# TensorE's order within an attention step: the fourth score after the value products

## The diff under test

The fourth score of a step (j = 3) is issued at the start of the next step, directly ahead of that step's first score. The second and third scores (j = 1, 2) are issued before the value products of the step before, with the second unit of maxima between them. The turn moves from ahead of score 0 to behind the first unit of maxima, and an extra tile takes the ring place ahead of the fourth score. ScalarE takes turn and extra tile in the new order of the ring, and the copy of `PV` moves from the middle of step 1 to the end of step 0.

```diff
 def score_at(p, s, j):
-    turns = min(p, ALL_PAIRS - 1) + (p < ALL_PAIRS - 1 and s >= turn_step(p))
-    return 1 + TILES * 4 * p + 4 * s + j + turns + extras_before(p, s)
+    turns = min(p, ALL_PAIRS - 1) + (p < ALL_PAIRS - 1 and (s, j) > (turn_step(p), 0))
+    return 1 + TILES * 4 * p + 4 * s + j + turns + extras_before(p, s) + (j == 3 and (p, s) in EXTRA)
 def turn_at(p):
-    return score_at(p - 1, turn_step(p - 1), 0) - 1 if p else 0
+    return score_at(p - 1, turn_step(p - 1), 0) + 1 if p else 0
 def extra_place(p, s):
-    return score_at(p, s, 3) + 1
+    return score_at(p, s, 2) + 1
...
             def pair(p):                      # TensorE
                 for s in range(TILES):
-                    if s == turn_step(p) and p + 1 < ALL_PAIRS:
-                        turn(p + 1)
+                    if s > 0:
+                        scores(p, s - 1, 3)
+                    elif p > 0:
+                        scores(p - 1, TILES - 1, 3)
                     scores(p, s, 0)
                     units = [(p + ahead, qt, hh) for ahead, qt in due(p, s) for hh in range(2)
                              if p + ahead < ALL_PAIRS]
                     for unit in units[:1]:
                         maximum(*unit)
+                    if s == turn_step(p) and p + 1 < ALL_PAIRS:
+                        turn(p + 1)
                     scores(p, s, 1)
                     for unit in units[1:]:
                         maximum(*unit)
+                    scores(p, s, 2)
                     if s > 0:
                         values(p, s - 1)
...
             for p in range(ALL_PAIRS):
                 pair(p)
+            scores(ALL_PAIRS - 1, TILES - 1, 3)
...
             def pair(p):                      # ScalarE
                 for s in range(TILES):
-                    if s == turn_step(p) and p + 1 < ALL_PAIRS:
-                        take_turn(p + 1)
                     step = TILES * p + s
                     for j in range(4):
+                        if j == 3 and (p, s) in EXTRA:
+                            kind, g, n = EXTRA[p, s]
+                            if kind in ("t", "q", "k", "n"):
+                                act.wait_ge(ring_full, extra_place(p, s) + 1)
+                                act_extra(kind, g, n, bank(extra_place(p, s)))
                         place = score_at(p, s, j)
...
                         nc.scalar.activation(PT[:, step % PT_STEPS, j, :], bank(place), ACT.Exp).then_inc(exp_done, 1)
-                        if s == 1 and j == 1 and p:
-                            copy_out(p - 1)
...
+                        if j == 0 and s == turn_step(p) and p + 1 < ALL_PAIRS:
+                            take_turn(p + 1)
+                    if s == 0 and p:
+                        copy_out(p - 1)
```

More of the change, by code:

```diff
@@ L458, in turn, with scores @@
                   .then_inc(ring_full, 1)
-            def scores(p, s, half):
+            def scores(p, s, j):
                 i = p % BUFS
-                if s == 0 and half == 0:
+                if s == 0 and j == 0:
                     if p == 0:
@@ L466, in scores @@
                     pe.wait_ge(ld_shift[i], 64 * (p // BUFS + 1))
[L467 to L473, removed]
+                half, hh = j // 2, j % 2
+                place = score_at(p, s, j)
+                rows = slice(64 * hh, 64 * hh + CROWS + 2)
+                wait_bank(place)
+                nc.tensor.matmul(bank(place), KD[rows, i, hh, s * 128:(s + 1) * 128],
+                                 QD[rows, i, hh, half * HALF:(half + 1) * HALF],
+                                 start=True, stop=True).then_inc(ring_full, 1)
             def values(p, s):
```

## What the kernel has to compute

```
x = x + attn(layernorm(x))           # q k^T / sqrt(8), softmax, times v, times Wo
h = layernorm(x)
q = (q / |q| + query_embedding) * softplus(temperature)
h = softmax(q k^T / sqrt(8)) v       # 16 heads, 1024 x 1024 scores each
gates = softmax(h Wr + br)           # the three largest of 15 are kept
sw = softmax(h Ws + bs)
out = h * sum(gates of shared and routed, weighed by sw)
x = x + out Wp + bp
```

## Where the time went without the edit

| | before |
|---|---|
| time, median of 3 runs | 806.38 us (803.5 to 809.91) |
| profiled execution | 803.37 us, span 801.5 us |
| TensorE matmul busy | 677.4 us (85%) |
| VectorE busy | 670.4 us (84%) |
| ScalarE busy | 589.1 us (73%) |
| GpSimd busy | 149.7 us (19%) |
| granted TensorE clock, mean | 0.968 |
| chain that ended last | PE 62%, ACT 18%, DVE 11%, issue 6% |

### Profiler output for the unedited kernel

One profiled execution on the slowest core, in us unless ns is written; L12 is line 12 of the kernel. 1 busy time (PEld: TensorE's weight loads), 2 busy tenths in 40 slices (PEclk: granted clock), 3 DMA queues, 4 the chain that ended last, 5 costly groups with the idle time before them and its releaser, 6 DMA issues.

```text
span 801.5 us, 12003 instructions
## 1 busy us (share of the span) xinstructions
PE 677.4 (85%) x4400; PEld 155.5 (19%) x4400; DVE 670.4 (84%) x796; ACT 589.1 (73%) x1156; POOL 149.7 (19%) x122
## 2 busy tenths in 40 slices
PE   4579888888888889888888888888888888888873
PEld 2121111111111222211111222221111111111212
DVE  2888899898989866898899876888888989889466
ACT  4456778888888676688888666678888888888780
POOL 3373000000001228390000133744000010000000
PEclk9577999999999999999999999999999999999998
DMA  3525111111113001132112211015111311110020
GB/s 96 184 75 186 43 44 45 44 44 45 44 44 99 26 25 44 41 132 99 39 34 70 67 44 40 5 56 190 44 45 45 102 45 41 43 40 11 5 76 27
DMA packets 29068, 48.74 MB, mean 61 GB/s; under 512 B 5973, under 2 KB 10101, under 8 KB 29009
## 3 DMA queue, kind: packets, MB, share of 16 engines
q1 hardware_dynamic: 25088, 34.92, 14.1%
q0 software_dynamic: 3920, 13.04, 4.7%
HBM read 31.38 MB, written 16.11 MB: 59 GB/s over the span
## 4 chain that ended last, share of the span: by engine, by line
PE 62%; ACT 18%; DVE 11%; issue 6%; POOL 2%; DMA 1%; DVEq 0%; ACTq 0%; POOLq 0%
PE PV L487 29%; PE RG L471 20%; ACT PT L616 17%; PE MX L422 7%; DVE NM L741 6%; ACT E L642 2%; PE RG L525 2%; PE RG L522 1%; DVE stats L824 1%; PE RG L530 1%; DVE VA L798 1%; POOL ONN L1084 1%; DMA X<-x 1%; PE RG L543 1%; DVE Z L962 1%
## 5 line engine op out<-in xcount | busy, mean ns | idle before, releaser
L741 DVE TENSOR_REDUCE NM<-MX 128x1 f32<-128x1024 f32 x512 | 602.6, 1219 | 83.1 <-PE MX L422 82.1
L616 ACT ACTIVATE PT<-RG 128x512 f32<-128x512 f32 x1024 | 533.6, 603 | 135.2 <-PE RG L471 133.6
L471 PE MATMUL RG<-QD,KD 50*128 50x512 bf16 x1024 | 292.9, 389 | 70.0 <-ACT PT L616 58.7
L487 PE MATMUL PV<-PT,VA 128*9 128x512 f32 x2048 | 271.2, 602 | 11.5 <-ACT E L642 10.3
L422 PE MATMUL MX<-KD,QD 48*128 48x512 bf16 x992 | 243.5, 386 | 4.3 <-DVE NM L741 4.1
L471 PEld LDWEIGHTS RG<-QD,KD 50*128 50x128 bf16 x1024 | 72.4, 93 | 419.0 <-ACT PT L616 322.6
L1071 POOL DMA_DIRECT2D ON<-head_sums x6 | 3.3, 550 | 311.7 <-DMA head_sums<-E 174.3
L487 PEld LDWEIGHTS PV<-PT,VA 128*9 128x9 f32 x2048 | 30.5, 88 | 120.1 <-ACT PT L616 90.2
L422 PEld LDWEIGHTS MX<-KD,QD 48*128 48x128 bf16 x992 | 51.1, 95 | 10.1 <-DVE NM L741 9.8
L1020 POOL TENSOR_TENSOR RN<-N,half_neg 128x64 f32<-128x64 f32 x4 | 42.2, 10560 | 35.3 <-ACT N L664 35.3
L642 ACT COPY E<-PV 128x512 f32<-128x512 f32 x32 | 19.0, 593 | 1.9 <-PE PV L487 1.9
(11 more groups left out here) (129 smaller groups left out, 264.8 us busy)
## 6 DMA issues: line engine op xcount, KB each, us to landing
QD<-q_parts SPq DMA_DIRECT2D x128, 96.0 KB
KD<-k_parts SPq DMA_DIRECT2D x128, 96.0 KB
q_parts<-QB POOLq DMA_DIRECT2D x9, 256.0 KB, 2.9
q_parts<-QB POOLq DMA_DIRECT2D x3, 768.0 KB, 4.6
k_parts<-KB POOLq DMA_DIRECT2D x9, 256.0 KB, 5.0
k_parts<-KB POOLq DMA_DIRECT2D x3, 768.0 KB, 7.5
head_sums<-E SPq DMA_DIRECT2D x124, 18.0 KB
QD<-NB SPq DMA_DIRECT2D x128, 2.0 KB
```

Source lines behind the costliest of these rows:

```text
L471: nc.tensor.matmul(bank(place), KD[rows, i, hh, s * 128:(s + 1) * 128], QD[rows, i, hh, half * HALF:(half + 1) * HALF], start=True, stop=T ...
L487: last = nc.tensor.matmul(PV[32 * g:32 * g + VROW, :], VA[:, p, v:v + VROW], PT[:, step % PT_STEPS, j, :], start=(s == 0), stop=(s == TILE ...
L616: nc.scalar.activation(PT[:, step % PT_STEPS, j, :], bank(place), ACT.Exp).then_inc(exp_done, 1)
L741: nc.vector.tensor_reduce(NM[:, pm % 2, c:c + 1], MX[:, hh, :], AX.X, ALU.max, negate=True)\
```

## Timing with the edit

The edit saved 4.8% of the run time.

The changed kernel takes 767.81 us (median of 4 runs, 766.45 to 769.11) against 805.95 us for the kernel before (median of 4 runs): a ratio of 0.9522, 95% interval 0.9479 to 0.9565. That is 38.1 us less.

The account below looks back on a forecast made before the run. The prediction took a loop through TensorE's order, with no engine full, to bound the plain step. Gains of 33, 8 and 3 us less 6 us lost made 38 us: 768 us, 8 in 10 between 755 and 789.

Parts of the forecast that it names:

- The loop and its size: Plain middle step: the loop through TensorE's order falls from 2.59 to 2.38 us, taken as 2.40; 33 us on 165 steps.
- The reason named for it: Plain step: the change takes the fourth score out of the loop, to run beside the next score 0.
- VectorE's two maxima fit just under the loop: Plain step: VectorE's maxima take 2.36 us against the new loop's 2.38 us, so the step is taken as 2.40 us.
- The forecast way to a slower kernel: Second maximum products wait for VectorE, adding 0.3 us per loop: steps 2.68 us, kernel 829 us; slower overall given 0.05.
- The copy steps: 31 steps with ScalarE's copy of 0.59 us: 8 us gained together, since the copy falls where the products follow it.
- The turn steps: 31 steps with a transpose ahead of score 1: about 0.2 us lost each, 6 us, as score 2 waits.
- The extra tiles: 29 steps with an extra tile: a gain of perhaps 0.1 us each, 3 us together.

## Looking back

### Why the prediction came out right, and which of its terms did not

The main cause: in each step (128 keys: four scores, four exponentials, four value products and two units of maxima) TensorE waits once for a ring bank, and after that wait the changed kernel issues one score and goes straight to the value products, where the kernel before issued a score and a pair of maxima products first. Of that pair the first product starts together with the score, so it is one matmul slot that goes: the distance from the waiting score to the products fell from 0.53 to 0.32 us, and the plain step (one without turn, copy or extra tile) from 2.59 to 2.37 us. With this move alone, and nothing else of the change, the kernel took 767.59 us against 804.5 us; with everything else of the change but this move, it took 811.08 us.

- **The loop and its size were right.** The prediction put the old step at 0.43 + 0.65 + 0.53 + 0.98 = 2.59 us and the new one at 0.65 + 0.32 + 0.98 + 0.43 = 2.38 us; measured 2.37 us. The forecast counted 0.2 us on 165 steps, 33 us. The 151 plain steps away from both ends gave 29.8 us, the first and last ones 2.6 us.
- **The reason named for it was wrong in one half.** The prediction said that the change takes the fourth score out of the loop. That by itself is worth nothing in a plain step: the deferred fourth score is replaced in the loop by the third, which waits for a bank just as long (0.65 us). Its own sum pointed elsewhere, since the only term that it shortened was one matmul slot between the waiting score and the products; but it did not say that this slot was that of the maxima, and the sentence credited the deferral. With only the maxima products moved, and the fourth score in its own step, the step has the same 2.37 us; with the fourth score deferred and the maxima products left behind the waiting score, it has 2.59 us as before.
- **VectorE did not take over.** The prediction had VectorE's two maxima fit just under the loop, and they do: 2.36 us of 2.37. With maxima over 768 keys instead of 1024 VectorE was idle 0.54 us a step and the plain step stayed at 2.37 us. The forecast way to a slower kernel, a wait for VectorE of 0.3 us ahead of the closing score (829 us), did not come. The second pair of maxima products does wait for VectorE, but in the plain step read from the trace it starts 0.37 us ahead of the score behind it, which waits for ScalarE's exponential: that wait falls in time that TensorE spends waiting anyway. The margin is small, as VectorE and the loop now take nearly the same time; with the narrower maxima the mean plain step was 2.37 us in place of 2.39 us.
- **The copy steps were mis-sized.** 8 us were given for the 31 steps in which ScalarE copies out the finished value products, because the products would follow the copy; the 23 of them without an extra tile and away from both ends gained 0.49 us each, 11.3 us. Moving the copy alone, to the end of the step before, took a copy step from 3.02 to 2.79 us and the kernel from 804.5 to 798.93 us. The other half comes with the deferred order, in which the products that the copy reads are done before ScalarE gets to it.
- **The turn steps were about right.** For a step in which the maxima are transposed through a ring bank 0.2 us lost was forecast, 0.28 us was measured (2.62 to 2.90 us), 8.2 us on 29 steps. The trace shows the forecast mechanism: score 2 follows score 1 by 0.48 us, since the turn's bank makes it wait for one more exponential.
- **The extra tiles were wrong in sign, in one kind.** A gain of 3 us, 0.1 us on each of 29 steps, was forecast and 0.8 us came. 25 of the 29 gained 7.4 us together, 0.3 us each, but the four steps that read the divided head sums lost 6.6 us. TensorE waits for GpSimd's result there, 7.3 us in two waits against 3.3 us. The first time, that tile starts 12.7 us after VectorE's reciprocals (241.6 to 254.3 us), and 12.1 us after them in the kernel before (252.2 to 264.3 us): this chain of transfers does not get shorter with the steps, so faster steps run into it. The longer waits are 4.0 of the 6.6 us. Behind each of them the tile's products ran at a granted clock of 0.50 in place of 1.00 and took 2.05 us in place of 1.13 us, 1.8 us in two tiles. What the last 0.8 us are, no run separates. With the maxima products moved alone these steps lost 2.2 us, with waits of 2.19 and 2.15 us and tiles of 1.13 and 1.33 us; with the copy moved alone they lost 2.9 us, and the second tile took 2.05 us at a clock of 0.50 after a wait of 2.24 us. So the clock can fall at this place without the new order of TensorE.

So the terms of the sum add up to 38 us in the forecast and to 36.3 us in the two traces: plain, first and last steps 33 and 32.4 us, copy 8 and 11.3 us, turn -6 and -8.2 us, extra tiles 3 and 0.8 us. That the median met the forecast to a fraction of a microsecond is partly luck, since the copy's error is set off by those of the turn and of the extra tiles.

A note on the busy share. In the stretch from 560 to 660 us the changed kernel's TensorE has 96.98 us of matmul busy time in 100 us, which looks full. The run with maxima over 768 keys shows that it isn't: it has 96.96 us in the same stretch, though its second pair of maxima products no longer waits for VectorE, and its third score still starts only 0.65 us after the exponential that frees its bank. The Trainium skill, Trainium Kernel Development and Optimization, "Performance Expectations", calls matmul busy time a bad metric for how close a kernel is to roofline, because matmuls are pipelined; this trace agrees that they are, since the four value products (eight records) are given 1.05 us and the next score starts 0.98 us after their start.

### What to carry to other kernels

On an engine that runs its instructions in order, find the one instruction of a step that waits for another engine, and look at what stands between it and the next work that the loop needs. Independent work belongs ahead of that wait, where it fills the idle time, and not behind it, where each slot is added to every step; here one slot of 0.21 us a step was worth 36.9 of 804.5 us. Before crediting a reordering with several parts, write the old and the new loop side by side: the part whose term differs is the cause, and the others can be tried without it.

### What the runs showed that was not expected

The whole reordering and the move of the maxima products alone take the same time, 767.81 and 767.59 us, by different steps: the small edit keeps copy steps of 3.02 us and has turn steps of 2.51 us, the full change has 2.53 us and 2.90 us. No run joined the moved maxima products to the moved copy without the rest, so whether both gains can be had together stays open. VectorE's maximum over 128 x 768 took 0.95 us on average and over 128 x 1024 1.22 us, so a quarter of the columns was worth 0.27 us.
